# The third output projection of an attention tile, moved behind one more batch of transposes and products

**Profiler page.** How to read it: one execution, slowest core, us unless ns; L and a number is a source line. 1 busy time by engine, 2 the same in 40 slices (tenths; PEclk the granted TensorE clock), 3 DMA queues, 4 the chain that set the end, 5 groups by cost and what they waited for, 6 DMA issues and landing times.

```text
span 6010.4 us, 86402 instructions; the slowest of 8 cores (5972.3 to 6010.4 us)
## 1 busy us (share of the span) xinstructions
PE 4537.4 (75%) x28932; PEld 2165.7 (36%) x28932; DVE 2737.8 (46%) x5280; ACT 2200.6 (37%) x5274; POOL 107.4 (2%) x175
## 2 busy tenths in 40 slices
PE   0006777777777777738888888888888886999999
PEld 0003333333333333413443444344434443444444
DVE  0365333444433334436666666666666664011111
ACT  3203444455444444524444444444444443000000
POOL 0000000000000000000000000000000000000000
PEclk9998777777777777769999999999999998999999
DMA  9891100000001000040111111111111112444443
GB/s 259 296 313 55 56 31 29 29 29 29 29 29 57 29 29 29 15 144 36 43 43 43 43 43 43 43 43 43 43 43 43 43 39 90 154 151 152 154 154 133
DMA packets 89823, 467.14 MB, mean 78 GB/s; under 512 B 7347, under 2 KB 7476, under 8 KB 64820
## 3 DMA queue, kind: packets, MB, share of 16 engines
q1 hardware_dynamic: 55924, 293.82, 15.3%
q0 software_dynamic: 33472, 167.79, 7.5%
HBM read 310.58 MB, written 159.38 MB: 78 GB/s over the span
## 4 chain that ended last, share of the span: by engine, by line
PE 56%; DVE 16%; ACT 10%; issue 7%; DMA 6%; DVEq 3%; another core or an unknown queue 1%; SPq 0%; ACTq 0%; POOL 0%; POOLq 0%
PE pb L530 15%; PE pb L332 12%; PE pb L500 10%; PE pb L508 10%; PE pb L392 6%; ACT esb L600 4%; DVE m_sb L893 3%; DVE hq_tm L895 3%; DMA stage<-wgT 2%; PE pb L486 1%; ACT L654 1%; ACT u_sb L657 1%; DVE ln L817 1%; DVE ln L816 1%
## 5 line engine op out<-in xcount | busy, mean ns | idle before, releaser
L500 PE MATMUL pb<-wgq_sb,xq_fm 128*128 128x512 bf16 x4096 | 1050.6, 403 | 80.3 <-ACT xq_fm L641 80.3
L508 PE MATMUL pb<-wuq_sb,xq_fm 128*128 128x512 bf16 x4096 | 987.3, 385 | 0.0
L530 PE MATMUL pb<-wdq_sb,hq_in 128*128 128x512 bf16 x4096 | 885.8, 379 | 39.7 <-DMA hq_in<-hq_scr 39.7
L332 PE MATMUL pb<-xn_fm,wqkvT_sb 128*128 128x512 bf16 x3072 | 706.8, 395 | 28.3 <-ACT xn_fm L557 28.3
L870 DVE SCALAR_TENSOR_TENSOR m_sb<-u_sb,agm,silug 128x512 f32<-128x512 f32 x512 | 382.8, 748 | 499.6 <-ACT u_sb L657 498.7
L508 PEld LDWEIGHTS pb<-wuq_sb,xq_fm 128*128 128x128 bf16 x4096 | 408.9, 100 | 512.8 <-issue 52.9
L530 PEld LDWEIGHTS pb<-wdq_sb,hq_in 128*128 128x128 bf16 x4096 | 401.1, 98 | 524.2 <-issue 42.1
L500 PEld LDWEIGHTS pb<-wgq_sb,xq_fm 128*128 128x128 bf16 x4096 | 395.2, 102 | 500.9 <-issue 171.6
L654 ACT ACTIVATE silug<-pb,agm 128x512 f32<-128x512 f32 x512 | 356.0, 695 | 333.8 <-PE pb L500 213.6
L918 DVE SCALAR_TENSOR_TENSOR out_sb<-pb,gam,xnsub 128x512 f32<-128x512 f32 x128 | 96.1, 751 | 833.3 <-PE pb L530 833.3
L332 PEld LDWEIGHTS pb<-xn_fm,wqkvT_sb 128*128 128x128 bf16 x3072 | 309.4, 101 | 420.6 <-issue 84.9
(11 more groups left out here) (123 smaller groups left out, 4994.1 us busy)
## 6 DMA issues: line engine op xcount, KB each, us to landing
xnsub<-xnew_scr SPq DMA_DIRECT2D x128, 512.0 KB, 3.4
hq_scr<-hq_fm POOLq DMA_DIRECT2D x64, 1024.0 KB, 4.1
hq_in<-hq_scr SPq DMA_DIRECT2D x64, 1024.0 KB, 7.1
stage<-wgT SPq DMA_DIRECT2D x16, 2048.0 KB, 13.8
stage<-wuT SPq DMA_DIRECT2D x16, 2048.0 KB, 11.8
stage<-wdT SPq DMA_DIRECT2D x16, 2048.0 KB, 10.7
x_sb<-x SPq DMA_DIRECT2D x16, 2048.0 KB, 12.6
xnew_scr<-xnew POOLq DMA_DIRECT2D x16, 2048.0 KB, 14.7
```

The source lines that it names most:

```text
L332: ins = t.matmul(P[2 + c % 2][:], wqkvT[:, m * 3072 + c * 128: m * 3072 + (c + 1) * 128], xn_fm[:, m * 512:(m + 1) * 512], start=(m == 0), ...
L500: ins = t.matmul(P[[2, 3, 0][jg % 3]][:], xq_fm[k % 2][:, m * 128:(m + 1) * 128], wgq[:, m * FI + pc * 512: m * FI + (pc + 1) * 512], star ...
L508: ins = t.matmul(P[[4, 5, 1][jg % 3]][:], xq_fm[k % 2][:, m * 128:(m + 1) * 128], wuq[:, m * FI + pc * 512: m * FI + (pc + 1) * 512], star ...
L530: ins = t.matmul(P[j % 4][:], hq_in[k % 2][:, m * 128:(m + 1) * 128], wdq[:, m * 1024 + pc * 512: m * 1024 + (pc + 1) * 512], start=(m == ...
```

**Timings so far.**

| | before |
|---|---|
| measured time, median | 6218.73 us (6217.44 to 6220.02) |
| time of the profiled execution | 6011.95 us |
| span of its slowest core | 6010.4 us |
| spans of all cores | 5972.3 to 6010.4 us |
| mean granted TensorE clock (share of full speed) | 0.891 |
| TensorE matmul busy | 4537.4 us (75%) |
| VectorE busy | 2737.8 us (46%) |
| ScalarE busy | 2200.6 us (37%) |
| projection matmuls (L392) | 1024, 344.0 us busy, 88.2 us of idle time before them |

**Task.**

```python
def attn(x, Wqkv, Wproj, bproj):            # x is layer-normed, n = 2048, 32 sequences
    qkv = einsum('bnm,fm->bnf', x, Wqkv).reshape(b, n, 16, -1)
    q, k, v = ...                           # 64 features each
    scores = einsum('bnhd,bngd->bnhg', q, k) / 8.0
    out = einsum('bnhg,bngd->bnhd', softmax(scores), v).reshape(b, n, -1)
    return einsum('bni,mi->bnm', out, Wproj) + bproj
x = x + attn(layernorm(x), ...)
x = x + ffn(layernorm(x), ...)   # act/weight quantization, silu(gate) * up, down
```

**Change tried.** The third quarter of the projection is issued after `t_at(13)` and `t_av(12)`; it stood before them, in the step of batch 15. ScalarE's and VectorE's programs are untouched.

```diff
                     elif bb == 12:
                         t_proj(1, 0)
                         t_proj(1, 1)
-                    elif bb == 15:
-                        t_proj(2, 0)
-                        t_proj(2, 1)
                 t_at(NBAT - 3)
                 t_av(NBAT - 4)
+                t_proj(2, 0)
+                t_proj(2, 1)
                 t_at(NBAT - 2)
                 t_av(NBAT - 3)
                 t_at(NBAT - 1)
```

**Forecast.** It took TensorE's ladder at each of 16 tile ends, where every wait is part of the kernel's time, as the bound; 1.0 us net per tile, 16 us, from 6218.7 gives about 6203 us; predicted 6202, range 6178 to 6221 us.

**Outcome.** Faster: a run takes 0.71% less time than it did.

The changed kernel takes 0.9929 of the time before (95% interval 0.9910 to 0.9949): its runs lie at 5972.5 to 5975.1 us, those of the kernel before, as they were now taken again beside it, at 6012.7 to 6021.7 us. That is 42 us, or 2.6 us for each of the 16 tiles. The plain medians over all runs (6169.79 us after, 6154.75 us before) and the 6218.73 us of the table before can't be compared with these, because in many executions of every kernel one die or both ran at a lower clock; the ratio leaves those out, and so does all that follows, in a trace also the cores of such a die.

What follows compares the result with a forecast made beforehand.

Steps and rivals of the forecast that it cites:

- the 2.59 us wait ahead of the third projection: TensorE's wait for the copy of batch 11; moved transpose goes into it, projection starts at most about 0.1 us later.
- two ScalarE copies: Copies behind the third projection, 0.58 and 0.38 us, to be hidden by its 5.6 us; about 0.75 us off the ladder.
- the further 0.2 to 0.5 us for the hand-over: In the 4.50 us ladder: extra saving from the hand-over and the two TensorE groups of 0.6 us, beyond the copies.
- the case in which the shorter ladder keeps the clock up: Last projection's first half, 3.27 against 1.90 us: 1.37 us times 16, another 22 us, 6181 us; one chance in five.
- The feared loss: Third projection: product put ahead delays it at low clock, 0.5 us more than the ladder gives back; 8 us, 6227 us.

**Why the prediction was right in its direction and wrong in its size.**

The prediction was 16 us less, at the most some 41 us; measured were 42 us less. The main cause of the 42 us is TensorE's clock. Before the change, in most tiles, it fell from 2.4 to 1.2 GHz in the ladder, the chain of short transposes and products ahead of the last of the four output projections of a tile, rose, and was low again for the first 6 us of the next tile's q, k and v matmuls (mean 0.50 of full). After the change it holds in the ladder and is low for only the first 3 us of q, k and v, and the first two projections of a tile are faster as well: on one core's nine middle tiles the q, k and v went from 45.48 to 43.91 us and the first two projections from 12.47 to 11.43 us, while the last projection's gain (5.71 to 4.29 us) went for the most part into a longer third projection (5.68 to 6.94 us). The whole tile went from 133.0 to 129.7 us.

What shows that it is the clock: with the old order and only nine unread matmuls in the waits of that ladder, which is as long as before, three runs took 5964 to 5967 us, some 45 us less than the kernel before and no worse than the change itself. Two more, with some tiles at a lowered clock, took 5986 and 6036 us, so the ratio of the runs (0.995, interval 0.9896 to 1.0004) just reaches no difference; the 14 dies that kept a mean clock of at least 0.889 lie at 5947.7 to 5976.9 us, all below the 27 of the kernel before (5986.6 to 6004.8 us). And with that fill in both kernels, new and old order are alike: 5965 and 5969 us against 5967 us.

Point by point:

- Right: that the 2.59 us wait ahead of the third projection takes in the moved transpose and product, and that two ScalarE copies vanish from behind it. The wait that ScalarE has there grew from 6.29 to 6.94 us, and the ladder went from 4.50 to 3.73 us, 0.77 us; the prediction had 0.75 for the copies.
- Too high: the further 0.2 to 0.5 us for the hand-over. The ladder gave none of it, and the third projection starts 0.21 us later, not 0.1. The two stretches that are order alone come to 0.56 us per tile, where the prediction had 1.0; and with the clock held by the fill, not even these show.
- The step that failed: the sum put the clock's effect at nothing, and the case in which the shorter ladder keeps the clock up was given one chance in five. It came out: the last projection ran at full clock in 53 of the 54 middle tiles whose records are complete, against 11 of 54 before, and 70 of 72 middle tiles are of the short kind, about 129.7 us, against 10 of 72 before.
- Luck in the size of that case: the prediction priced it at 1.37 us per tile, the last projection's first half, 38 us in all with the 16. That is near the 42 measured, but for another reason. The last projection did give 1.42 us, and the third took 1.26 of it back; the 2.6 us of q, k and v and of the first two projections (1.57 and 1.04) stand in no term of the prediction.
- The evidence for a higher chance lay in the trace of before. The last projection's two halves, 3.27 and 1.90 us for the same eight matmuls, were read; that another core of the same execution did the first half in 1.89 us after an equally long ladder, in tiles 3.4 us shorter, was not looked up. A cost that some cores have and others don't is one that a small change can switch.
- The feared loss, a third projection pushed later while the clock is low, exists: 0.21 us later and 1.26 us longer. The prediction's way to a loss had it cost 0.5 us more than the ladder gives back, and with the ladder's 0.77 us it does cost 0.7 us more; the last projection and the next tile more than make that good.

The Trainium skill, in "TensorE: Matmul & The Clock Gate", section "What's actually happening", says that the low clock is the default and activity releases it, and that the hardware's watch on it is free-running, "it doesn't reset when your kernel starts". The trace agrees with the first in that the ladder filled with matmuls (busy for 4.22 of 4.43 us) kept a clock that fell in the unfilled one (2.23 of 4.43 us), and with the second in that one program, in one execution, had its third projection at a mean clock of 0.76 on one core and 0.59 on another, with tiles of 133.1 and 129.8 us. With such a watch a change of 0.77 us in the ladder need not be worth 0.77 us, and here the kernel gained 2.6 us per tile.

The two parts of the change are not equal. The transpose of batch 13 moved alone gave the full gain (0.9938, interval 0.9915 to 0.9960; ladder 3.9 us). The product of batch 12 moved alone left the ladder at 4.42 us, most tiles near 133 us, and no difference beyond its interval (0.997, 0.9911 to 1.0030). With both moved and the ladder lengthened again to about 4.5 us by two idle copies on ScalarE, the last projection was slow in every tile counted and the runs lay at 5989 to 6019 us (0.9974, interval 0.9913 to 1.0036). So the length of the unfilled ladder tips the clock ahead of the last projection: that projection was slow in 43 of 54 tiles at the old length, in 1 of 54 after the change, and in 54 of 54 with the ladder lengthened again. But 40 of these last 54 tiles were short all the same, 129.7 us, with q, k and v of 42.5 us. Why the clock falls a second time, in the next tile's q, k and v, in some tiles and not in others was not settled, nor why the clock holds through a ladder of 4.4 us in some; lengths between 3.9 and 4.4 us were not tried.

**What to carry to other kernels.**

When TensorE walks a chain of short operations in step with another engine, ask of the heavy matmuls behind it at what clock they run, and compare cores and tiles of one trace: two durations for the same eight matmuls (here 1.9 and 3.3 us) are a sign that a few tenths of a microsecond in that chain can be worth several microseconds, or nothing. Then add up the whole period of the loop before putting a price on it: here the slow matmuls next to the chain were offset by faster ones ahead of it, and the price was paid some 10 us later. A fill of unread matmuls in the waits is a quick way to tell a gain of order from one of clock: if old and new order agree under the fill, and the fill gives the gain to the old one, the order by itself was not the cause.

**What was not expected of the hardware.**

- The tile has preferred lengths. Most middle tiles of the kernel before are 133.1 us long (53 of 72), nearly all after 129.7 us, and the new order with a long ladder has both and nothing between. A ladder of 3.66 and one of 4.42 us, both filled, give the same tile of 129.7 us: what the shorter one saves is lost again, mostly in a third projection that runs longer at the low clock (6.92 against 6.07 us). Why these lengths was not settled.
- 144 extra 512-column matmuls (nine per tile) made the kernel about 45 us faster (5964 to 5967 against 6012 us), as they only filled waits and kept the clock at 1.00.
- A fall of the clock at the end of a tile is not paid where it shows first. The last projection takes 5.71 against 4.29 us, but the third ahead of it 5.68 against 7.11 us, 11.4 us together in either case; the long tiles of the kernel before lose their time 10 us after the ladder, in the q, k and v of the next tile (45.48 against 42.53 us).
